# Ranks of all tokens held in SBUF from the token phase to the slot pass

**Profiler page.** How to read it: one execution, slowest core, us unless ns; L and a number is a source line. 1 busy time by engine, 2 the same in 40 slices (tenths; PEclk the granted TensorE clock), 3 DMA queues, 4 the chain that set the end, 5 groups by cost and what they waited for, 6 DMA issues and landing times. The chain is left out here.

```text
span 4018.8 us, 64097 instructions
## 1 busy us (share of the span) xinstructions
PE 2553.6 (64%) x20970; PEld 1289.1 (32%) x20970; DVE 3233.2 (80%) x4350; ACT 2511.9 (63%) x1684; POOL 2458.5 (61%) x1748
## 2 busy tenths in 40 slices
PE   5661556666667666667888864566656666665566
PEld 3440112322223222246677641122222222222224
DVE  6886998999998999833333359999999999999993
ACT  1110978887878887743333337777777777777773
POOL 2222887778786786813333457677777677776762
PEclk9885978998888888878999988778878787878886
DMA  7883122322222222126888851222222222222222
GB/s 257 305 307 99 37 75 68 110 68 77 75 67 83 92 81 71 59 77 202 240 240 241 245 175 32 63 70 75 66 74 67 74 66 75 64 75 67 75 60 82
DMA packets 376226, 445.80 MB, mean 111 GB/s; under 512 B 49185, under 2 KB 291697, under 8 KB 376050
## 3 DMA queue, kind: packets, MB, share of 16 engines
q1 hardware_dynamic: 293106, 283.77, 22.5%
q0 software_dynamic: 58752, 148.46, 11.3%
q10 hardware_dynamic: 24192, 11.02, 1.0%
HBM read 239.08 MB, written 204.02 MB: 110 GB/s over the span
## 5 line engine op out<-in xcount | busy, mean ns | idle before, releaser
L1093 DVE SCALAR_TENSOR_TENSOR u_dve<-s_win,rpos,ps_here 128x512 f32<-128x512 f32 x1792 | 1226.7, 739 | 155.7 <-PE ps_here L1176 71.8
L1193 PE MATMUL ps_l<-u_dve,wsel 128*32 128x512 f32 x6144 | 955.3, 746 | 570.4 <-ACT u_dve L1003 337.9
L947 POOL TENSOR_TENSOR u_pool<-s_win 128x4096 f32<-128x4096 f32 x128 | 1021.4, 7980 | 15.6 <-PE ps_l L1193 12.9
L1003 ACT ACTIVATE u_dve<-u_dve 128x4096 f32<-128x4096 f32 x224 | 809.7, 3615 | 217.6 <-DVE u_dve L1093 217.1
L1088 DVE TENSOR_TENSOR u_dve<-s_win,ps_here 128x4096 f32<-128x4096 f32 x160 | 703.2, 4410 | 0.0
L926 POOL DMA_INDIRECT xslot_dram<-xr,slot_now x512 | 509.0, 994 | 151.4 <-issue 146.6
L935 POOL DMA_INDIRECT yg<-yslot_dram,slot_now x512 | 496.2, 969 | 164.6 <-issue 144.1
L1001 ACT ACTIVATE u_dve<-u_dve,bdmg_sb 128x4096 f32<-128x4096 f32 x128 | 474.6, 3708 | 152.6 <-DVE u_dve L1088 152.3
L1193 PEld LDWEIGHTS ps_l<-u_dve,wsel 128*32 128x32 f32 x6144 | 206.1, 125 | 997.8 <-issue 566.0
L1001 ACT ACTIVATE u_pool<-u_pool,bdmg_sb 128x4096 f32<-128x4096 f32 x128 | 473.8, 3701 | 38.6 <-POOL u_pool L947 38.6
L1386 DVE TENSOR_TENSOR hs<-sg,ps_e 128x512 f32<-128x512 f32 x168 | 115.5, 688 | 382.9 <-ACT sg L1371 382.9
(11 more groups left out here) (143 smaller groups left out, 3324.1 us busy)
## 6 DMA issues: line engine op xcount, KB each, us to landing
band<-band_dram SPq DMA_DIRECT2D x32, 2048.0 KB
xslot_dram<-zero SPq DMA_DIRECT2D x16, 2688.0 KB, 10.1
xs<-xslot_dram SPq DMA_DIRECT2D x168, 256.0 KB, 3.6
yslot_dram<-ys POOLq DMA_DIRECT2D x168, 256.0 KB, 3.3
band_dram<-ml SPq DMA_DIRECT2D x64, 512.0 KB
we<-in_w_expert SPq DMA_DIRECT2D x336, 64.0 KB, 2.8
s_win<-s_dram SPq DMA_DIRECT2D x64, 288.0 KB, 8.2
s_dram<-s_sb POOLq DMA_DIRECT2D x16, 1024.0 KB, 4.6
```

The source lines that it names most:

```text
L947: pool.tensor_tensor(item_buffer(n), windows(par, ty, d0, 8), s_win[:, par, ty, PAD:PAD + TC].unsqueeze(1).to_broadcast([P, 8, TC]), ALU.s ...
L1003: act.activation(u, u, ACT.Gelu).then_inc(gelu_done, 1)
L1093: last = dve.scalar_tensor_tensor(out=item_buffer(n)[:, d, :], in0=s_win[:, par, ty, d0 + d + 1:d0 + d + 1 + TC], scalar=rpos[:, d0 + d:d0 ...
L1193: last = pe.matmul(ps_l[32 * g:32 * g + 32, cgrp % 2, ty, :], wsel[:, ty, q, :], item_buffer(n)[:, d, :], start=(q == 0), stop=(q == 3))
```

**Old kernel.**

- median of 3 runs: 4009.31 us (3991.65 to 4016.83)
- profiled execution: 4020.27 us, span 4018.8 us
- VectorE (DVE) busy: 3233.2 us, 80%
- TensorE (PE) busy: 2553.6 us, 64%
- ScalarE (ACT), GpSimd (POOL) busy: 63%, 61%
- DMA: 445.80 MB, mean 111 GB/s

**Reference program.**

```python
x = L0_attn_x                                   # (8, 1024, 128) f32
xn = _layernorm(x)
# attention: 16 heads, windows of 64 keys, gelu "bond" and "damage" terms, softmax
# ffn, 160 experts, top 8 of each token:
probs = sigmoid(xn @ router_w.T + expert_bias)  # (8192, 160)
top_w, top_idx = top_k(probs, 8)
top_w = top_w / (sum(top_w) + 1e-9) * 2.5
routed = sum over the 8 experts e of a token: top_w * (silu(xn @ w_gate[e].T) @ w_down[e].T)
shared = silu(xn @ w_gate_shared.T) @ w_down_shared.T
return x + attention(xn) + routed + shared
```

**Modification.**

`ranks_all`, 128 x 64 x 160 f32 (40 KB a partition), is reserved before the token phase and released after the slot pass. VectorE writes a chunk's ranks into its part of it, and GpSimd adds the mask in place; the store to `rank_dram`, its semaphore and the wait on it are gone, as is the load in the slot pass. The slot pass becomes straight code on VectorE alone: the add of chunk `it + 1` is issued ahead of the four `max` of chunk `it`, and one cast turns all 64 x 8 slots into integers at the end, in place of one cast per chunk.

```diff
+        routing = ctx.enter_context(ExitStack())
+        ranks_all = sb("ranks_all", [P, NCH * J, NE], F32, routing)
...
-            rank_sb = sb("rank_sb", [P, J, NE], F32, c)
...
-                        pool.tensor_tensor(rank_sb[:], rank_sb[:], unchosen[:], ALU.add).then_inc(rank_masked, 1)
-                        pool.wait_ge(rank_masked, it + 1)
-                        pool.dma_start(chunk_rows(rank_dram, it), rank_sb[:]).then_inc(stored["rank"], 16)
+                        ranks = ranks_all[:, bass.ds(it * J, J), :]
+                        pool.tensor_tensor(ranks, ranks, unchosen[:], ALU.add).then_inc(rank_masked, 1)
...
-                            if some(16 * it):
-                                dve.wait_ge(stored["rank"], 16 * it)
-                            dve.tensor_tensor(rank_sb[:].rearrange("p (a b) e -> p a b e", a=2),
+                            dve.tensor_tensor(ranks_all[:, bass.ds(it * J, J), :].rearrange("p (a b) e -> p a b e", a=2),
...
-            rk = sb("rk", [P, 2, J, NE], F32, c)
-            slotf = sb("slotf", [P, 2, NS], F32, c)
+            slotf = sb("slotf", [P, NCH * J, TOPK], F32, c)
...
-                            sp.dma_start(rk[:, u], chunk_rows(rank_dram, 2 * k + u)).then_inc(ranks_in[u], 16)
...
-                            dve.wait_ge(ranks_in[u], 16 * k + 16)
...
-                            dve.tensor_tensor(rk[:, u], rk[:, u], carry[:].unsqueeze(1).to_broadcast([P, J, NE]),
-                                              ALU.add).then_inc(slot_step, 1)
-
-                            dve.wait_ge(slot_step, (1 + J) * it + 1)
-                            dve.sem_inc(held, 1)
-                            for j in range(J):
-                                dve.max(slotf[:, u, j * TOPK:(j + 1) * TOPK], rk[:, u, j, :]).then_inc(slot_step, 1)
-                            dve.wait_ge(slot_step, (1 + J) * (it + 1))
-                            dve.tensor_copy(slots_all[:, bass.ds(it * NS, NS)], slotf[:, u]).then_inc(slots_ready, 1)
-                    peeled(dve, NCH // 2, body)
+                    def move(it):
+                        ranks = ranks_all[:, it * J:(it + 1) * J, :]
+                        dve.tensor_tensor(ranks, ranks, carry[:].unsqueeze(1).to_broadcast([P, J, NE]), ALU.add)\
+                            .then_inc(slot_moved, 1)
+
+                    move(0)
+                    for it in range(NCH):
+                        if it + 1 < NCH:
+                            move(it + 1)
+                        dve.wait_ge(slot_moved, it + 1)
+                        for j in range(it * J, (it + 1) * J):
+                            last = dve.max(slotf[:, j, :], ranks_all[:, j, :])
+                        last.then_inc(slot_sorted, 1)
+                    dve.wait_ge(slot_sorted, NCH)
+                    dve.tensor_copy(slots_all[:], slotf[:].rearrange("p j k -> p (j k)")).then_inc(slots_ready, 1)
+                    dve.wait_ge(slots_ready, 1)
+        routing.close()
```

More of the change, by code:

```diff
@@ L77, in moe_attention_layer @@
         xn_dram = dram("xn_dram", (NTOK, C))
-        rank_dram = dram("rank_dram", (NTOK, NE))
         part_dram = dram("part_dram", (NTOK, C))
@@ L288, in moe_attention_layer @@
             rank_done, rank_ready, carry_used = sem("rank_done"), sem("rank_ready"), sem("carry_used")
-            stored = {n: sem(f"stored_{n}") for n in ("xn", "s", "v", "part", "rank")}
+            stored = {n: sem(f"stored_{n}") for n in ("xn", "s", "v", "part")}
             STEPS = 3 * J + 10
@@ L615, in moe_attention_layer @@
         with ExitStack() as c:
-            rk = sb("rk", [P, 2, J, NE], F32, c)
-            slotf = sb("slotf", [P, 2, NS], F32, c)
-            ranks_in = [sem(f"ranks_in{u}") for u in range(2)]
-            slot_step, slots_ready = sem("slot_step"), sem("slots_ready")
+            slotf = sb("slotf", [P, NCH * J, TOPK], F32, c)
+            slot_moved, slot_sorted, slots_ready = sem("slot_moved"), sem("slot_sorted"), sem("slots_ready")
             with nc.Block() as block:
[L621 to L627, removed]
-                            sp.dma_start(rk[:, u], chunk_rows(rank_dram, 2 * k + u)).then_inc(ranks_in[u], 16)
-                    peeled(sp, NCH // 2, body)
@@ L631, in _ @@
                 @block.vector
                 def _(dve):
-                    def body(k):
-                        for u in range(2):
-                            it = 2 * k + u
-                            dve.wait_ge(ranks_in[u], 16 * k + 16)
-                            if some(2 * (k - 1) + u + 1 if some(k) else 0):
-                                dve.wait_ge(slots_ready, 2 * (k - 1) + u + 1 if some(k) else 0)
-                            dve.tensor_tensor(rk[:, u], rk[:, u], carry[:].unsqueeze(1).to_broadcast([P, J, NE]),
-                                              ALU.add).then_inc(slot_step, 1)
-                            dve.wait_ge(slot_step, (1 + J) * it + 1)
-                            dve.sem_inc(held, 1)
-                            for j in range(J):
-                                dve.max(slotf[:, u, j * TOPK:(j + 1) * TOPK], rk[:, u, j, :]).then_inc(slot_step, 1)
-                            dve.wait_ge(slot_step, (1 + J) * (it + 1))
-                            dve.tensor_copy(slots_all[:, bass.ds(it * NS, NS)], slotf[:, u]).then_inc(slots_ready, 1)
@@ L648, in _ @@
-                    peeled(dve, NCH // 2, body)
-                    dve.wait_ge(slots_ready, NCH)
+                    def move(it):
[10 more added lines that the diff above has]
+                        last.then_inc(slot_sorted, 1)
```

**Estimate beforehand.** The slot pass was taken to be entirely on the path, with every other engine waiting for VectorE. Saving 16.3 us there, 17.3 us with the barrier, gave 3992 us, 8 in 10 between 3976 and 4010.

**Outcome.** Change in run time: -0.65%.

The changed kernel took 3982.34 us, the median of 9 runs (3962.94 to 3996.02), against 4012.39 us for the kernel before on the same chip. The ratio is 0.9935, with a 95% interval of 0.9909 to 0.9962: 26 us less, give or take 11, where the medians differ by 30 us. One of the nine launches of the kernel before took 5590.22 us, a slow outlier, and does not count in the ratio.

A forecast was written before the change was run, and what follows sets the result against it.

The forecast's parts named there:

- The store off the path: Token phase: the ranks' store costs nothing inside the loop; only the last store shows at the closing barrier, 1 us.
- The store of the tile experts stays: Before the slot pass: the 10.6 us wait for this store carries no ranks, does not overlap the pass, and stays.
- The sum of the pass: Slot pass: 16 x 1.83 = 29.3 us plus 0.7 us for one cast, 30 us, saving 16.3 us.
- the period: Slot pass: 1.83 us a chunk, the add and four maxima, with waits covered by the next chunk's add.
- the rest of the old chunk's 2.7 us: Old slot pass: beyond add 0.82 us and maxima 1.01 us, waits for loads and own results, loop and cast.
- The way to the other side: Attention halves and experts, over 3600 us: another clock or buffer phase swallows the gain, 4018 us; no separate chance given.

**Why the prediction was right.**

The change was expected to take the reload out of the slot pass (the stage that adds `carry` to the ranks and takes the maxima) and to let VectorE run through it, for a launch of 3992 us, 17.3 us less, within 1% of the kernel before. It measured 3982.34 us, 26 us less by the ratio (interval 15 to 37 us), and 15 us less (6 to 24 us) in a second set of runs on another chip. The main cause of the gain is the slot pass, in which every other engine waits for VectorE: it went from 46.8 us to 27.3 us, 19.5 us of the 21.6 us by which the attention begins earlier. A delay of 72.8 us put behind the pass lengthened the launch by 71.6 to 73.3 us, with a standard error of 6 us, so what is saved there is saved at the end.

**The store off the path.** The prediction counted nothing for it within the token loop, since VectorE was busy 233 of 274 us and never waited for it, and 1 us at the barrier. With the store put back alone, VectorE ended the token loop at 311.7 us against 312.7 us without it, so the loop did not pay, and VectorE waited 1.57 us at the barrier in place of 0.31 us. That is 1.3 us, and right; the block behind the barrier began 1.0 us earlier with the change than before. Four traces of kernels with the store show 1.49 to 1.62 us of this wait, eight without it 0.31 or 0.32 us.

**The store of the tile experts stays.** This store of 3 KB, the expert of each tile of slots, holds up the barrier in front of the pass. It was said to be untouched, and it was: 9.5 us of waiting in the changed kernel, 10.6 us before. It had landed after 11.0 us before, 9.8 us in the first trace of the changed kernel and 11.2 us in the second, so the 1.1 us it gives to the 21.6 us is chance.

**The sum of the pass.** Sixteen chunks at 1.83 us and one cast made 30 us, against 46.3 us before, up to the last cast. By the same end it took 26.8 us, or 27.3 us with the barrier, so the saving of 16.3 us was 19.5 us. The term that was too large is the period: 1.83 us added up the add's 0.82 us and the maxima's 1.01 us as the profile lists them, but an instruction of VectorE that waits for nothing starts before the one in front has ended. The maxima began 0.73 us after an add and the next add 0.91 us after them, 1.64 us, which makes 3.0 us over sixteen chunks; the cast took 0.43 us and not 0.7 us. The length of an instruction is thus not what it costs in a row of others; the distance between starts is.

**What the gain consists of.** The prediction put the rest of the old chunk's 2.7 us down to loads, waits for its own results, loop and cast, without sizes. With the loads alone replaced by copies of ScalarE the pass took 39.3 us, so the loads cost 7.5 us, or 8.2 us with the 0.8 us that VectorE waited for the first copy. In straight code on ranks in SBUF, with the order of before, it took 34.3 us: 4.2 to 5.0 us for the loop with its double buffer and one more semaphore increment a chunk. The last 7.0 us are the order: each chunk's maxima waited for their own add, each cast for its maxima, and each add for the cast; of 0.47 us a chunk, 0.21 us are the cast itself, which the change makes once and not sixteen times. So the larger part of the gain is not the trip through DRAM that the change took away, but the rewriting of the pass that came with it. A kernel that kept the store and the loads, and only queued the loads ahead of a straight pass, had a pass of 31.4 us and a ratio of 0.9945 to the kernel before, within the spread of the changed kernel's own.

**The way to the other side.** The attention and the experts, 3637 us of the launch, might have run otherwise after a shorter rest of TensorE. In the traces they lasted 3639.6 us before and 3636.9 us after, but a second trace of the changed kernel has 3629.1 us, and the same code took 3615.6 to 3641.6 us in twelve traces. So nothing was swallowed that these runs could show, and a few microseconds either way stay open. The granted clock goes with that spread: of 29 launches of the kernel before on one chip, the longest, 4042.02 us, had a mean of 0.831, and the shortest, 3991.32 us, one of 0.848. The 26 us of the first measurement do not show a further gain, since the second was 15 us. That a single measurement lands within 10 us of the forecast is partly luck: launches of the changed kernel spread by 33 us among 9, more than the whole effect. What was foreseen is the mechanism and 17.3 of the 21.6 us in the trace.

**What remained.** The core still rests some 10 us for the store of 3 KB of tile experts, which nothing needs before the experts. With prefix sums and slot pass in one block, so that it lands beside the pass, the attention begins 10.9 us earlier against the changed kernel on the same chip, and the launch was shorter by 7.5 us by means, with a standard error of 4 us. With half of the adds on GpSimd besides, the trace gains 1.4 us more, and the launch had the shortest median of all, 3978.44 us, a ratio of 0.9931 to the kernel before. Whether what these two save reaches the end in full was not settled.

**What to carry to other kernels.**

Read a stage that stands alone between two barriers by its own span: what is saved there reaches the end, and what is saved beside a busier engine does not. Before a round trip through DRAM is removed, ask how much of its stage is data and how much is the order of the instructions around it; here the loads were 7.5 to 8.2 us of the 19.5 us, and asking for them earlier would have hidden about 3.4 us of that. Where the code behind a change spreads by more than the change is worth, read the change in the trace, and do not read the difference of two launches as a cause. In a chain on one engine, put the next chunk's independent instruction between a result and its use, and count by distances between starts.

**What the runs showed of the hardware.**

- A store of 768 elements of 4 bytes, 3 KB, landed 9.5 to 11.4 us after its issue, while the last store of 320 KB in the token phase landed after 3.0 us, and the sixteen of them after 3.0 to 7.8 us. By the Trainium skill, page DMA: Bandwidth & Descriptors, section Rules for kernel authors, a last dimension that is not contiguous becomes one descriptor for each element. The trace agrees: while this store alone was under way the DMA engines moved 784 packets, each under 512 bytes.
- The page VectorE: DVE Perf Modes of the Trainium skill, section The DRAIN you can't avoid, says that a semaphore between instructions of VectorE costs nothing extra, from eight copies timed with a semaphore behind each and with one behind the last. Here the maxima behind an add of 0.82 us began 0.73 us after its start when they waited for an earlier result, 0.85 us when they waited for that add, and 0.97 us when a further semaphore was incremented in between. For these instructions the measurement decides: a wait on the instruction right in front cost 0.12 us each time.
- A copy of VectorE on 128x32 elements took 3.51 us beside a clearing of GpSimd of 3.51 us that began with it. Of the 32 such copies in the kernel before the median took 0.17 us and the longest 4.37 us. Both instructions begin at the barrier behind the slot pass, in all twelve traces:

```profile
357.58 3.51 POOL L883 MEMSET v_msk<- 128x4096 f32 x1 [47.75 <-POOLq L615]
357.62 3.51 DVE L1034 COPY slot_now<-slots_all 128x32 uint32<-128x32 uint32 x1 [0.52 <-PEq L615]
```
